# Cross attention scored and summed for four query tiles at a time, with a fourth expert converted late

### Which function is being tuned?

```python
x = x + _L0_attn_ref(_layernorm(x), ...)      # 16 heads of 16, one shared K and V, causal
x = x + _L0_xattn_ref(_layernorm(x), ctx_1024, ctx_1024, ...)
x = x + _L0_ffn_ref(_layernorm(x), ...)

# _L0_xattn_ref, 16 heads of 16, 77 context rows
attn = jnp.einsum('bhnd,bhsd->bhns', q, k) * SCALE
attn = jax.nn.softmax(attn, axis=-1)
out = jnp.einsum('bhns,bhsd->bhnd', attn, v)
return out @ W_out + b_out

# _L0_ffn_ref
probs = jax.nn.softmax(x @ gate_w.T, axis=-1)
top2_p, top2_i = jax.lax.top_k(probs, 2)
hh = jax.nn.gelu(jnp.einsum('nd,edf->nef', x, w1) + b1, approximate=False)
all_out = jnp.einsum('nef,efd->ned', hh, w2) + b2
```

### What does the change do?

The four X items of a chunk (512 queries) get one head item. `st` multiplies one head's keys with 512 queries, in 2 matmuls a step instead of 8 of 128 queries; a step now covers two heads of 512 queries. `pv` of the chunk is four quads of 4 matmuls, each quad copied (`yf`) to a buffer of its own among six (two in STG, four in the area of expert 5), and each tile's `ytr` gathers its columns from all four. So `st` of a chunk waits for the maxima of all four items, and `ytr` of all four comes after the last quad. Projections and additions remain per item. The expert order, the places of the loads and conversions, and of the router's steps are moved: four experts instead of three have places that count from the end of the cross attention, and the `low` parts of the last one stand behind the last `choices`.

```diff
-    ROUNDS = ((4, 0), (5, 1), (13, 0), ... (2, 0), (3, 1), (7, 2), (6, 3))
+    ROUNDS = ((4, 0), (13, 1), (8, 0), ... (2, 2), (3, 0), (7, 2), (6, 3), (5, 2))
...
-        YF = STG[:, 2 * 512:4 * 512].rearrange("p (a t) -> p a t", a=2)
+        YFS = ([STG[:, u * 512:(u + 1) * 512] for u in range(2, 4)] +
+               [BIGBUF[:, 5 * 2 * WPE + u * 512:5 * 2 * WPE + (u + 1) * 512] for u in range(4)])
...
+        heads = [*range(N), *range(N, 2 * N, 4)]
...
-            return t % NT + 1 if kind == "S" else 1
+            return t % NT + 1 if kind == "S" else HG
...
+        def folded(m):
+
+            return YFS[m % 2 if m < N else (m - N) % len(YFS)]
+
+        def fold_of(n, a):
+
+            return n if n < N else n // 4 * 4 + a
...
-            flat = [(n, p) for n in range(2 * N) for p in range(2 * quads(n))]
+            flat = [(n, p) for n in heads for p in range(2 * quads(n))]
...
+            for n in range(N, 2 * N):
+                begin[n], done[n] = begin[n // 4 * 4], done[n // 4 * 4]
...
+                turn += 0.0 if n < N else 0.5 * (3 - n % 4)
...
+                if n < N:
+                    put += [(z + 1.05, ("yf", n, 0))]
+                else:
+                    put += [(begin[n] + 2 * (n % 4 + 1) + 1.05, ("yf", n, 0))]
+                    z += 0.8 * (n % 4) if n < 2 * N - 4 else 0.5 * (n % 4)
...
-                    q = min(need[(kind, c)] - (20 if f == 1.0 else 12), limit)
+                    q = min(need[(kind, c)] - (20 if f == 1.0 else 8.5), limit)
...
-            put += [(z + 18.0, ("load", E - 3, 0)), (z + 22.0, ("load", E - 2, 0)), (end + 3.0, ("load", E - 1, 0)),
...
+            put += [(z + 20.5, ("load", E - 4, 0)), (z + 27.0, ("load", E - 3, 0)), (end + 4.5, ("load", E - 2, 0)),
...
+                    (end + 4.2, ("load", E - 1, 0)), (end + 3.95, ("rs", 0, 0)), (end + 4.6, ("rs", 0, 1)),
+                    (end + 7.5, ("low", E - 2, 0)), (end + 7.6, ("low", E - 2, 1))]
...
-                            act.wait_ge(st_full, unit_at[(number[("X", 4 * slot_ + 3)], 3)] + 1)
+                            act.wait_ge(st_full, unit_at[(number[("X", 4 * slot_)], 4 * HG - 1)] + 1)
+                        elif slot_ == 5:
+                            act.wait_ge(yf_turned, 2 * N)
...
             probabilities(12, N)
             choices(12, N)
+            low_parts(E - 1, 0)
+            low_parts(E - 1, 1)
             dve.wait_ge(ranked, 1)
...
-                        pe.wait_ge(mrows[n % 4], 32 * (n // 4 + 1))
+                        for a in range(n % 4, n % 4 + 1 if what == "S" else 4):
+                            pe.wait_ge(mrows[a], 32 * (n // 4 + 1))
...
-                                ins = mm(o_[0:S, a * P:(a + 1) * P], KT2[rows, b, h + a, 0:S], QT[rows, c, h + a, col:col + P],
-                                         start=a == 0, stop=a == HG - 1, skip_group_check=True)
...
+                            ins = mm(o_[0:S, :], KT2[rows, b, h + k // 2, 0:S], QT[rows, c, h + k // 2, :], start=True, stop=True)
...
-                        for a in range(HG):
-                            for g in range(G):
-                                ins = mm(bank(PV_BANK)[32 * g:32 * g + 32, a * P:(a + 1) * P], V2X[:, b, g * HG + a, :],
-                                         PRING[(q + PLACE_OF[g]) % RING][0:S, a * P:(a + 1) * P], start=a == 0, stop=a == HG - 1,
-                                         skip_group_check=True)
+                        for g in range(G):
+                            ins = mm(bank(PV_BANK)[32 * g:32 * g + 32, :], V2X[:, b, g * HG + k, :],
+                                     PRING[(q + PLACE_OF[g]) % RING][0:S], start=True, stop=True)
...
-                        ins = tr(home[:, a * P:(a + 1) * P], YF[:, n % 2, a * P:(a + 1) * P], ident[:])
+                        turned_ = folded(n)[:, a * P:(a + 1) * P] if what == "S" else folded(fold_of(n, a))[:, col:col + P]
+                        ins = tr(home[:, a * P:(a + 1) * P], turned_, ident[:])
```

More of the change, by code:

```diff
@@ L48, in decoder_layer @@
     assert LAT == P and WPE == FC * D and KQ <= 96 and HG * P == 512 and S <= SP
-    ROUNDS = ((4, 0), (5, 1), (13, 0), (8, 1), (9, 0), (11, 1), (10, 2), (12, 0), (0, 1), (1, 2), (2, 0), (3, 1), (7, 2), (6, 3))
-    ROUND_AT = ((-40.0, -35.0), (-32.0, -27.0), (-24.0, -19.0), (-8.0, 3.0), (-6.0, 5.4), (5.2, 8.4), (7.0, 10.6), (9.0, 13.0),
-                (11.4, 15.0), (13.4, 18.0), (16.0, 25.0))
+    ROUNDS = ((4, 0), (13, 1), (8, 0), (9, 1), (11, 0), (10, 2), (12, 1), (0, 0), (1, 1), (2, 2), (3, 0), (7, 2), (6, 3), (5, 2))
+    ROUND_AT = ((-40.0, -35.0), (-30.0, -25.0), (-16.0, 1.5), (-14.0, 4.2), (4.0, 7.2), (6.8, 10.6), (9.0, 13.0), (11.4, 15.0),
+                (16.0, 19.0), (18.0, 25.0))
     assert len(ROUNDS) == E
@@ L171, in decoder_layer @@
         YT = sb("YT", [P, 2, C, P])
-        scratch = sb("scratch", [P, 1])
+        scratch = sb("scratch", [P, 4])
         scratch_act = sb("scratch_act", [P, 2])
@@ L352, in schedule @@
                 z = done[n]
-                put += [(z + 1.05, ("yf", n, 0)), (z + 2.0, ("ytr", n, 0)), (z + 2.3, ("yn", n, 0)), (z + 3.0, ("yt", n, 0)),
+                if n < N:
[3 more added lines that the diff above has]
+                    z += 0.8 * (n % 4) if n < 2 * N - 4 else 0.5 * (n % 4)
+                put += [(z + 2.0, ("ytr", n, 0)), (z + 2.3, ("yn", n, 0)), (z + 3.0, ("yt", n, 0)),
                         (z + 4.0, ("proj", n, 0)), (z + 4.3, ("add", n, 0)), (z + 5.2, ("stat", n, 0))]
@@ L378, in schedule @@
             for n in range(NC):
-                put += [(done[number[("X", 4 * n + 3)]] + d, o) for d, o in (
+                put += [(done[number[("X", 4 * n + 3)]] + d + (2.4 if n < NC - 1 else 1.5), o) for d, o in (
                     (5.5, ("pow", n + 2 * NC, 0)), (5.8, ("xn3", n, 0)), (6.2, ("rx", n, 0)), (6.6, ("rx", n, 1)),
@@ L387, in schedule @@
             end = done[number[("X", N - 1)]]
-            put += [(z + 18.0, ("load", E - 3, 0)), (z + 22.0, ("load", E - 2, 0)), (end + 3.0, ("load", E - 1, 0)),
[L389 to L392, removed]
+            put += [(z + 20.5, ("load", E - 4, 0)), (z + 27.0, ("load", E - 3, 0)), (end + 4.5, ("load", E - 2, 0)),
+                    (end + 0.5, ("high", E - 4, 0)), (end + 1.6, ("high", E - 4, 1)), (end + 2.2, ("high", E - 3, 0)),
+                    (end + 3.1, ("high", E - 3, 1)), (end + 6.8, ("high", E - 2, 0)), (end + 6.9, ("high", E - 2, 1)),
+                    (end + 9.1, ("high", E - 1, 0)), (end + 9.2, ("high", E - 1, 1)), (end + 1.5, ("low", E - 4, 0)),
+                    (end + 1.9, ("low", E - 4, 1)), (end + 3.3, ("low", E - 3, 0)), (end + 3.6, ("low", E - 3, 1)),
+                    (end + 4.2, ("load", E - 1, 0)), (end + 3.95, ("rs", 0, 0)), (end + 4.6, ("rs", 0, 1)),
+                    (end + 7.5, ("low", E - 2, 0)), (end + 7.6, ("low", E - 2, 1))]
             put.sort(key=lambda o: o[0])
@@ L462, in decoder_layer @@
         unit_at, quad_at = {}, {}
-        for n in range(2 * N):
+        for n in heads:
             for u in range(4 * quads(n)):
@@ L753, in _ @@
                 elif kind == "yf":
-                    act.wait_ge(pv_done, quad_at[(n, quads(n) - 1)] + 1)
-                    if n >= 2:
+                    lead = n if n < N else n // 4 * 4
+                    act.wait_ge(pv_done, quad_at[(lead, quads(n) - 1 if n < N else n % 4)] + 1)
+                    if n >= N + len(YFS):
+                        act.wait_ge(yf_turned, (n - len(YFS)) // 4 * 4 + 4)
+                    elif 2 <= n < N + 2:
                         act.wait_ge(yf_turned, n - 1)
-                    nc.scalar.copy(YF[:, n % 2, :], bank(PV_BANK)).then_inc(yf_ready, 1)
+                    nc.scalar.copy(folded(n), bank(PV_BANK)).then_inc(yf_ready, 1)
                 elif kind == "yt":
@@ L980, in _ @@
                     elif last:
-                        nc.vector.memset(scratch[:], 0.0).then_inc(nm_ready, 1)
+                        nc.vector.memset(scratch[:, n % 4:n % 4 + 1], 0.0).then_inc(nm_ready, 1)
                 elif kind == "yn":
@@ L1263, in _ @@
                     if k == 0:
-                        pe.wait_ge(mrows[n % 4], 32 * (n // 4 + 1))
+                        for a in range(n % 4, n % 4 + 1 if what == "S" else 4):
+                            pe.wait_ge(mrows[a], 32 * (n // 4 + 1))
                     if q + 1 >= RING_AT:
                         pe.wait_ge(p_ready, q + 1 - RING_AT + 1)
[L1268 to L1275, removed]
-                                ins = mm(o_[0:S, a * P:(a + 1) * P], KT2[rows, b, h + a, 0:S], QT[rows, c, h + a, col:col + P],
-                                         start=a == 0, stop=a == HG - 1, skip_group_check=True)
-                            if a == HG - 1 or (what == "S" and j < i):
-                                ins.then_inc(st_full, 1)
+                    for u in range(2):
+                        o_, rows, h = bank((q + u) % RING_AT), slice(HALF * u, HALF * u + KM), (k % 2) * HG
```

(18 more changed lines are left out.)

### What did one profiled run look like?

How to read it: one execution, slowest core, us unless ns; L and a number is a source line. 1 busy time by engine, 2 the same in 40 slices (tenths; PEclk the granted TensorE clock), 3 DMA queues, 4 the chain that set the end, 5 groups by cost and what they waited for, 6 DMA issues and landing times.

```text
span 729.4 us, 14255 instructions
## 1 busy us (share of the span) xinstructions
PE 568.5 (78%) x4861; PEld 299.3 (41%) x4861; DVE 442.1 (61%) x856; ACT 394.8 (54%) x894; POOL 177.9 (24%) x329
## 2 busy tenths in 40 slices
PE   4879888888779888878897788789537989999910
PEld 1522312322232333223223556566416767777700
DVE  2485844858256776768524756855783555555548
ACT  2304534665546554656676756665305667677633
POOL 3010002000101000021412422320113667666510
PEclk9956977999799998989999867998559999999975
DMA  7410000003030000112263344320204222222254
GB/s 221 118 29 2 2 1 1 2 2 73 1 73 2 2 2 2 59 50 82 58 188 74 103 164 133 119 90 31 87 8 153 86 84 89 84 86 82 65 215 159
DMA packets 32289, 52.51 MB, mean 72 GB/s; under 512 B 5221, under 2 KB 22030, under 8 KB 31325
## 3 DMA queue, kind: packets, MB, share of 16 engines
q1 hardware_dynamic: 25612, 35.34, 16.7%
q0 software_dynamic: 4320, 11.80, 5.4%
q10 hardware_dynamic: 2288, 4.47, 1.6%
HBM read 36.92 MB, written 14.29 MB: 70 GB/s over the span
## 4 chain that ended last, share of the span: by engine, by line
PE 52%; DVE 23%; DMA 8%; issue 7%; POOL 6%; ACT 3%; ACTq 1%; DVEq 0%; POOLq 0%
PE ps L1292 9%; DMA XN<-by_token,index 7%; DVE nmx L972 7%; PE ps L1247 6%; PE ps L1273 4%; PE ps L1320 4%; PE ps L1391 4%; DVE nm L972 3%; PE ps L1253 3%; PE ps L1282 2%; PE ps L1404 2%; PE ps L1191 2%; POOL by_choice L650 2%; PE ps L1181 2%; PE ps L1175 1%
## 5 line engine op out<-in xcount | busy, mean ns | idle before, releaser
L751 ACT ACTIVATE ARENA<-ps 128x512 f32<-128x512 f32 (+1 forms) x264 | 143.2, 596 | 87.7 <-PE ps L1273 40.2
L972 DVE TENSOR_REDUCE nmx<-ps 128x2 f32<-128x1024 f32 (+3 forms) x108 | 125.8, 1182 | 63.2 <-PE ps L1253 36.4
L972 DVE TENSOR_REDUCE nm<-ps 128x12 f32<-128x924 f32 (+4 forms) x76 | 74.1, 987 | 47.4 <-PE ps L1253 28.1
L634 POOL TENSOR_SCALAR mrest<-nm 128x16 f32<-128x16 f32 x32 | 14.4, 450 | 333.9 <-DVE scratch L981 185.1
L1292 PE MATMUL ps<-ARENA,XN 128*32 128x512 f32 x432 | 85.0, 670 | 0.5
L1247 PE MATMUL ps<-BIGBUF 48*128 48x512 f16 (+3 forms) x384 | 62.6, 360 | 24.7 <-DVE nmx L972 7.8
L1391 PE MATMUL ps<-XN,BIGBUF 128*128 128x128 f16 x1080 | 69.0, 222 | 2.8 <-issue 2.8
L1273 PE MATMUL ps<-BIGBUF 51*128 51x512 f16 x288 | 59.6, 410 | 9.7 <-ACT ARENA L751 5.1
L1391 PEld LDWEIGHTS ps<-XN,BIGBUF 128*128 x1080 | 64.8, 99 | 4.9 <-DVE XN L1096 2.1
L751 ACT ACTIVATE STG<-ps 128x512 f32<-128x512 f32 (+1 forms) x88 | 47.8, 595 | 27.4 <-PE ps L1273 16.0
L650 POOL DMA_INDIRECT by_choice<-XN,dest x45 | 52.4, 1165 | 38.9 <-DVE XN L1117 38.6
(11 more groups left out here) (217 smaller groups left out, 1008.8 us busy)
## 6 DMA issues: line engine op xcount, KB each, us to landing
BIGBUF<-in_L_ffn_w_dram SPq DMA_DIRECT2D x20, 512.0 KB, 5.2
query_parts<-BIGBUF SPq DMA_DIRECT2D x16, 256.0 KB, 2.2
BIGBUF<-query_parts SPq DMA_DIRECT2D x16, 256.0 KB, 4.6
XN<-in_L_ffn_w_dram SPq DMA_DIRECT2D x6, 512.0 KB, 5.5
X<-in_x_dram SPq DMA_DIRECT2D x4, 512.0 KB, 6.4
BIGBUF<-query_parts SPq DMA_DIRECT2D x16, 128.0 KB, 3.7
by_token<-XN ACTq DMA_DIRECT2D x4, 512.0 KB, 3.2
BIGBUF<-by_choice SPq DMA_DIRECT2D x8, 256.0 KB, 6.7
```

Source lines behind the costliest of these rows:

```text
L751: nc.scalar.activation(PRING[q % RING][0:rows], bank(q % RING_AT)[0:rows], ACT.Exp, scale=SCALE).then_inc(p_ready, 1)
L972: ins = nc.vector.tensor_reduce(dst.rearrange("p (a h) -> p a h", a=width)[:, :, h0:h0 + nh], ps[:, ring_home[o]:ring_home[o] + width, 0:n ...
```

### How long did it take before?

| | |
|---|---|
| median of 3 runs | 730.12 us (723.35 to 740.18) |
| profiled execution | 731.16 us, its span 729.4 us |
| busy share of the span | PE 78%, DVE 61%, ACT 54%, POOL 24% |
| mean granted TensorE clock | 0.875 |
| chain that ended last | PE 52%, DVE 23%, DMA 8%, issue 7%, POOL 6%, ACT 3% |

### What was predicted before the run?

TensorE was taken to bound the cross stage, though not alone, with its ordered list waiting on other engines. Gains of 9 less 4.5 given back made about 5 us less: 725 us, 8 in 10 between 711 and 738.

### Did it help?

Change in run time: +3.0%.

The changed kernel takes 748.97 us (median of 4 runs, 744.95 to 750.18), the kernel before 727.07 us beside it. The ratio is 1.0298, 95% interval 1.0253 to 1.0342. The forecast was 725 us.

What follows compares the result with a forecast made beforehand.

Steps and rivals of the forecast that it cites:

- the wide matmuls themselves save almost nothing: Cross stage: one tile's weighted sums take 1.01 us, a 512-column quad's 0.99, 16 of either, so under 1 us goes.
- fewer waits for GpSimd: Cross stage: with four items' maxima made ahead of one block of scores, TensorE waits less, gaining 6 to 8 us.
- the rows by DMA: Cross stage: scores no longer wait for each tile's rows from the DMA, gaining another 2 to 4 us.
- the clock stays as it was: Cross stage, 410 to 500 us: granted clock read as falling to 0.66; the sum gave no term for a change.
- the four last tiles: After the last quad, four tiles instead of one remain to be turned, projected and added, costing 2 to 4 us.
- the late expert: Between choices and ranking, the last expert's two low parts at 1.13 us each cost about 1 to 2 us net.
- The strongest way to the other side: Cross stage: late queries and maxima stall TensorE before scores, clock stays lower, four tails run in sequence: 738 us; slower by over 2% 0.07.

### Why was the prediction wrong?

The measured outcome is 749.0 us against 727.1, where about 725 was forecast. Its main cause, as far as the runs show it, is TensorE's clock. Between the 13th of the 32 attention items and the last variance, TensorE was busy 189.2 us instead of 169.7 with work that is the same 149.4 us at full clock. The mean granted clock fell from 0.88 to 0.79, and the time at 1.2 GHz went from 50 to 98 us. Those 19.4 us of longer busy time are most of the 22.6 us lost there in the profiled executions. When 58 matmuls that nothing reads were put into TensorE's gaps, the clock was 0.88 again and the changed kernel took 736.8 us instead of 749.0, or 1.0188 of the kernel before instead of 1.0298; the kernel before stayed at 726.5 (0.9984) with the same ones.

So the test gives back a third to a half of the loss. The trace gives more of it to the clock, but 12.1 of its 19.4 us lie ahead of the first cross exponential, in a stretch whose length varied by 9 us between executions of one order.

The second cause is the experts, the new order and the fourth late conversion: alone in the kernel before they cost 8 us (737.4 beside 729.6), with the clock unchanged (0.867 and 0.868). Grouping without them was not run, nor the moved query preparation by itself.

- **That the wide matmuls themselves save almost nothing: right.** The grouped order with narrow matmuls took 752.1 us, 1.0296 of the kernel before, where the changed kernel has 1.0298.
- **That fewer waits for GpSimd would save 6 to 8 us, and 2 to 4 more for the rows by DMA: wrong, and this is the step that failed first.** The wait for GpSimd did shrink as priced, from 12.7 us in 13 times to 4.9 in 2, and from the first cross exponential on from 7.5 us to 1.2. For the rows there was nothing to win: in the kernel before no wait of TensorE in these stretches is put down to a DMA. And TensorE's idle time didn't shrink: 40.0 us before, 43.2 after. Each engine walks one list, so a step that no longer waits lets it run to the next step whose operand isn't there: the router's transposes now wait for the layernorm (5.9 us in 3 times), the maxima for VectorE. I had priced a wait by its row and not asked what stood behind it. The two gains also add up to 10 us by their middles, where the sum has 9, which changes nothing.
- **That the clock stays as it was: wrong, and this is the largest miss.** The prediction read a clock of 0.66 in single stretches and took it as a given of the stage. The sum had no term for it, though the busy time it multiplies is 170 us. A change from 0.88 to 0.79 with the same work is worth 19 us in the traces, four times the gain that was forecast, and 7 to 12 us by the test with idle matmuls.
- **That the four last tiles cost 2 to 4 us: too little for the stretch, though they are no cause by themselves.** From the last exponential to the last variance it is 24.9 us instead of 11.1, with 3.9 us won over the cross attention itself, so 10 us net. In that tail TensorE is busy for 16.3 us at a clock of 0.73 (6.4 before), and VectorE has low parts (2.35 us for a pair) and the ranking's first half between the additions of the four tiles. With the last chunk put back tile by tile the tail shrank by 4.9 us, the cross attention ahead of it grew by 8.1, and the kernel took 749.7 us.
- **That the late expert costs 1 to 2 us: too little by a factor of four to eight.** I counted the two low parts that stand behind the choices, and they came out as counted: 2.27 us in the chain instead of 1.13. The new order of the experts and the moved conversions had no term. With the experts' part alone the stretch behind the last exponential was 16.2 us instead of 11.1, with VectorE busy for 3.6 us more, and from the last variance to the end it was 217.5 instead of 213.6. In the changed kernel that end is 214.9 us, so how the 8 us spread there is not shown.
- **The strongest way to the other side (late maxima, low clock, four tails, 738 us) named the right things with too small a price.** Putting the first chunk back tile by tile took 741.8 us, 7 us less than the changed kernel. The trace gives most of the earlier start of the cross attention to the clock (0.91 against 0.82), not to waits, so that the maxima are the reason is not shown.

That activity matters for the clock fits the Trainium skill, "TensorE: Matmul & The Clock Gate", Part 1: there the throttled state is the default "and activity releases the throttle". The trace of the changed kernel with the idle matmuls agrees with it, 98 us at half clock without them and 53 with them. In the kernel before the same matmuls left the time as it was. The trace also shows a limit of reading it off the busy share: from 454 to 476 us the clock is 0.50 throughout while TensorE is recorded as busy for 18.5 of 22 us.

What stays open: which property of the grouped order makes the clock fall. The idle matmuls ahead of the router's transposes alone gave 737.8 us, those ahead of the query preparation and of one turn of maxima alone 739.3, both together 736.8. Between the first cross exponential and the last variance each kind gave back about half of what both did (126.8 and 126.3 us, 122.5 with both, 130.1 with none), in one trace each, and the second kind did so with 4 idle matmuls in that stretch against 32 of the first. And 93.0, 95.5 and twice 102.2 us were measured for one stretch of the same order ahead of that, so one profiled execution is not enough to put the loss at one place in it.

### What carries over to other kernels?

Where one engine bounds the kernel and its clock moves, compare busy time times granted clock first: if it is equal in both kernels, the engine's work is the same and its longer busy time is clock. Regrouping work that flows through in-order lists moved the waits here and didn't remove them; a wait that is taken away counts only up to the next operand that isn't ready. A few matmuls that nothing reads, put where TensorE waits, are a cheap test of whether half clock is a price: they won 8 to 12 us here, and nothing clear of noise in the kernel before. Before a stretch of one trace is explained, see how long it is in the traces of other kernels that have the same order there.

### What did the hardware show that I had not expected?

The same order of instructions took 93.0, 95.5 and twice 102.2 us in one stretch, with TensorE's busy time at 74.1, 76.3 and 84.4 us (both times) and the clock at 0.93, 0.91 and 0.82. And TensorE stayed at 1.2 GHz for stretches in which it had hardly a gap: 11.1 of 12 us busy from 416 to 428 us at 0.50. The clock of the long low stretch around 454 us had fallen after a wait of 1.7 us, ahead of the longer one of 3.0 us. Adding 58 matmuls to TensorE lowered its busy time, from 189.2 to 185.7 us.
